# Cross-attention kernel: the running maximum turned in 32x32 blocks on VectorE and moved to the query rows by DMA

**Trace summary.** One profiled execution on the slowest core, in us unless ns is written; L12 is line 12 of the kernel. 1 busy time (PEld: TensorE's weight loads), 2 busy tenths in 40 slices (PEclk: granted clock), 3 DMA queues, 4 the chain that ended last, 5 costly groups with the idle time before them and its releaser, 6 DMA issues.

```text
span 2429.1 us, 80788 instructions
## 1 busy us (share of the span) xinstructions
PE 2359.9 (97%) x34129; PEld 1451.3 (60%) x34129; DVE 2080.3 (86%) x3171; ACT 1891.7 (78%) x3594; POOL 151.0 (6%) x409
## 2 busy tenths in 40 slices
PE   8999999999999999987999999999999999999989
PEld 3566666666666666644445666666666666666543
DVE  3799999999999999944337999999999999999354
ACT  4588888888888888954332888888888888888822
POOL 4200000000000000001000000000000000000000
PEclk9999999999999999988996999999999999999989
DMA  4311111111110000021002000000000000000000
GB/s 172 127 45 45 45 45 45 45 45 45 45 45 35 34 34 34 5 111 41 14 5 73 34 34 34 34 34 34 34 34 34 34 34 34 34 33 13 3 1 9
DMA packets 43044, 99.50 MB, mean 41 GB/s; under 512 B 7060, under 2 KB 19640, under 8 KB 42424
## 3 DMA queue, kind: packets, MB, share of 16 engines
q1 hardware_dynamic: 41192, 93.97, 10.7%
q10 hardware_dynamic: 1488, 0.34, 0.1%
HBM read 77.11 MB, written 15.74 MB: 38 GB/s over the span
## 4 chain that ended last, share of the span: by engine, by line
DVE 57%; PE 37%; ACT 2%; issue 1%; DMA 1%; POOL 1%; SPq 0%; ACTq 0%; POOLq 0%; DVEq 0%
DVE m_part L901 55%; PE ps L1216 11%; PE ps L1226 9%; PE ps L1349 5%; PE ps L1186 4%; PE ps L1357 4%; ACT probs L719 1%; PE ps L1140 1%; PE ps L1107 1%; ACT q_ring L709 1%; DVE m_neg L909 1%; PE ps L1239 1%; PE ps L1369 1%; DMA w_att<-in_wq 0%; DMA k_parts<-k_ring 0%
## 5 line engine op out<-in xcount | busy, mean ns | idle before, releaser
L901 DVE TENSOR_REDUCE m_part<-ps 128x1 f32<-128x494 f32 (+1 forms) x2774 | 1917.3, 767 | 92.4 <-PE ps L1216 80.5
L719 ACT ACTIVATE probs<-ps 128x512 f32<-128x512 f32 (+1 forms) x3264 | 1715.5, 597 | 231.9 <-PE ps L1186 192.1
L1186 PE MATMUL ps<-q_ring,k_ring 35*128 35x512 f32 x3264 | 1142.9, 447 | 3.0 <-ACT probs L719 0.4
L1216 PE MATMUL ps<-k_ring,q_ring 33*128 33x494 f32 x3328 | 1114.9, 440 | 8.5 <-DVE m_part L901 4.0
L1226 PE MATMUL ps<-probs,v_all 128*9 128x128 f32 x26112 | 919.0, 274 | 0.0
L1226 PEld LDWEIGHTS ps<-probs,v_all 128*9 128x9 f32 x26112 | 605.2, 90 | 311.2 <-issue 253.2
L1216 PEld LDWEIGHTS ps<-k_ring,q_ring 33*128 33x128 f32 x3328 | 531.7, 186 | 381.3 <-issue 202.0
L1186 PEld LDWEIGHTS ps<-q_ring,k_ring 35*128 35x128 f32 x3264 | 546.5, 184 | 49.8 <-ACT q_ring L709 26.5
L584 POOL TENSOR_SCALAR m_cut<-m_neg 128x4 bf16<-128x4 f32 x64 | 12.9, 202 | 1834.3 <-DVE m_neg L909 1804.8
L772 ACT ACTIVATE probs<-ps,b_col 128x512 f32<-128x512 f32 x32 | 20.3, 684 | 66.9 <-PE ps L1349 66.9
L1021 DVE TENSOR_TENSOR probs<-big,ps 128x512 f32<-128x512 f32 x40 | 25.0, 682 | 44.2 <-ACT probs L760 25.0
(11 more groups left out here) (147 smaller groups left out, 688.3 us busy)
## 6 DMA issues: line engine op xcount, KB each, us to landing
k_ring<-k_parts SPq DMA_DIRECT2D x372, 96.0 KB
k_ring<-k_parts SPq DMA_DIRECT2D x124, 112.2 KB
q_ring<-q_parts SPq DMA_DIRECT2D x240, 32.0 KB
big<-in_mask_t SPq DMA_DIRECT2D x10, 640.0 KB, 7.8
k_parts<-k_ring SPq DMA_DIRECT2D x12, 512.0 KB, 3.3
k_parts<-big SPq DMA_DIRECT2D x12, 512.0 KB, 3.1
o_t<-o_raw SPq DMA_DIRECT2D x254, 4.0 KB
big<-in_w SPq DMA_DIRECT2D x1, 2048.0 KB, 10.0
```

The costliest lines, as they stand in the source:

```text
L719: A(kept(n, t)[0:k, :], ps[0:k, e_bank(unit), :], ACT.Exp, scale=SCALE).then_inc(sem(f"exp_done{l}"), 1)
L901: V.tensor_reduce(m_part[:, n % 2, j:j + m], ps[:, i % MB:i % MB + m, 0:MW], AX.X, ALU.max).then_inc(sem(f"mx_done{l}"), 1)
L1186: pe.matmul(bank, k_ring[0:ROWS_EXP, koff:koff + P], q_ring[0:ROWS_EXP, qoff:qoff + HALF], start=not masked, stop=True).then_inc(sem(f"sco ...
L1216: pe.matmul(bank, q_ring[row:row + ROWS_MAX, qoff:qoff + P], k_ring[row:row + ROWS_MAX, koff:koff + MW], start=not masked, stop=True).then ...
```

**Timings so far.**

| | us |
|---|---|
| median of 3 runs | 2441.87 |
| lowest, highest | 2423.94, 2448.54 |
| profiled execution, its own time | 2431.29 |
| profiled execution, span | 2429.1 |
| TensorE busy (share of the span) | 2359.9 (97%) |
| VectorE busy | 2080.3 (86%) |
| ScalarE busy | 1891.7 (78%) |
| GpSimd busy | 151.0 (6%) |

**Reference program.**

```python
qh = (q @ Wq.T + bq).reshape(b, t, h, d).transpose(0, 2, 1, 3)
kh = (k @ Wk.T + bk).reshape(b, -1, h, d).transpose(0, 2, 1, 3)
vh = (v @ Wv.T + bv).reshape(b, -1, h, d).transpose(0, 2, 1, 3)
attn = jnp.einsum('bhtd,bhsd->bhts', qh, kh) * scale
attn = jax.nn.softmax(attn, axis=-1)
out = jnp.einsum('bhts,bhsd->bhtd', attn, vh)
...
x = x + jnp.tanh(g_xattn[0]) * _L0_xattn_ref(_layernorm(x, axis=-1), ctx_1024, ctx_1024, ...)
x = x + jnp.tanh(g_ffn[0]) * _L0_ffn_ref(_layernorm(x, axis=-1), ...)
x = x + jnp.tanh(g_xattn[1]) * _L1_xattn_ref(ctx_1024, ctx_1024, _layernorm(x, axis=-1), mask, ...)
x = x + jnp.tanh(g_ffn[1]) * _L1_ffn_ref(_layernorm(x, axis=-1), ...)
```

**Modification.** VectorE's native 32x32 block transpose takes the place of the four matmuls and the ScalarE copy. GpSimd now splits the negative maximum into two parts (high and low, `m_hl`), VectorE transposes the 128x32 tile block by block (`m_rows`) two reductions after the whole maximum, and four DMAs, one per 32 partitions, move the rows into the query tile; for all but the first half head they are issued by SyncE's queue, ahead of key groups 2 and 3. The items run 15 ahead instead of 12, and the burst of four items is burst 2 instead of burst 8 of a half head. The expert weights are loaded in half heads 2 and 4 of each layer's loop instead of ahead of the loop.

```diff
-AHEAD = 12
+AHEAD = 15
 BURST = 3
 NB = NT // BURST
 VH = 2 * H
-FULL_BURST = 8
-ROWS_AT = 16
-MPARTS = 3
+FULL_BURST = 2
+ROWS_GROUP = 2
+TURN_AFTER = 2
+SQUARE = 32
...
-    steps = [[("score", n, BURST * b + i) for i in range(BURST)] for b in range(NB)]
-    if n + 1 < VH:
-        steps[ROWS_AT - 1].append(("rows", n + 1, 0))
-    return steps
-
-
-SCORES = [("rows", 0, 0)] + [u for n in range(VH) for step in score_bursts(n) for u in step]
+    return [[("score", n, BURST * b + i) for i in range(BURST)] for b in range(NB)]
+
+
+SCORES = [u for n in range(VH) for step in score_bursts(n) for u in step]
...
-        m_left = sb("m_left", [P, 2, NPAIR])
-        m_cut = sb("m_cut", [P, NPAIR, MPARTS], BF16)
-        ident_b = sb("ident_b", [P, P], BF16)
+        m_hl = sb("m_hl", [P, 2, SQUARE], F32R)
+        m_rows = sb("m_rows", [P, 2, SQUARE])
...
+        def move_maximum(eng, n, b):
+
+            off = n % QRING * HALF
+            rows = q_ring[KR + 1:KR + 1 + PARTS, off:off + HALF].rearrange("a (p x) -> a p x", p=NPAIR)
+            eng.dma_start(rows[:, :, SQUARE * b:SQUARE * b + SQUARE].bitcast(F32),
+                          m_rows[SQUARE * b:SQUARE * b + PARTS * NPAIR, n % 2, :]).then_inc(sem("rows_in"), 16)
...
-                sp.dma_start(w1_0, a["w1_0"].rearrange("e d f -> d e f")).then_inc(sem("experts_in0"), 16)
...
+            def load_experts(l, n):
+
+                if n == 2:
+                    if l:
+                        sp.wait_ge(sem("v_proj1"), NCH)
+                        sp.wait_ge(sem("k_proj1"), NCH)
+                    sp.dma_start((w1_0, w1_1)[l], a[f"w1_{l}"].rearrange("e d f -> d e f")).then_inc(sem(f"experts_in{l}"), 16)
+                if n == 4:
+                    sp.dma_start((w2_0, w2_1)[l].rearrange("p e t d -> p (e t) d"),
+                                 a[f"w2_{l}"].rearrange("e (t f) d -> f (e t) d", f=P)).then_inc(sem(f"experts_in{l}"), 16)
+
+            def first_maximum(l):
+
+                sp.wait_ge(sem("m_turned"), l * VH + 1)
+                move_maximum(sp, 0, 0)
+                move_maximum(sp, 0, 1)
+
             def load_heads(l):
 
                 for n in range(VH - 1):
-                    if n % 2 and n // 2 + KRING < H:
-                        for g, (_, c1) in enumerate(K_GROUPS):
+                    keys_left = n % 2 and n // 2 + KRING < H
+                    for g, (_, c1) in enumerate(K_GROUPS):
+                        if g == ROWS_GROUP:
+                            sp.wait_ge(sem("m_turned"), l * VH + n + 2)
+                            for b in range(P // SQUARE):
+                                move_maximum(sp, n + 1, b)
+                        if keys_left:
                             sp.wait_ge(sem(f"scored{l}"), SCORE_AT["score", n, min(4 * c1, NT) - 1] + 1)
                             load_keys(l, n // 2 + KRING, g)
                     if n + QRING < VH:
                         sp.wait_ge(sem(f"scored{l}"), SCORE_AT["score", n, NT - 1] + 1)
                         load_queries(l, n + QRING)
                     move_out(l, n)
+                    load_experts(l, n)
...
             load_first0()
+            first_maximum(0)
...
+            first_maximum(1)
             load_heads(1)
...
-                if n:
-                    pool.wait_ge(sem(f"scored{l}"), SCORE_AT["rows", n - 1, 0] + 1)
-                of, left = m_neg[:, n % 2, :], m_left[:, :, :]
-                link(nc.gpsimd.tensor_scalar(m_cut[:, :, 0], of, 1.0, 0.0, ALU.mult, ALU.add))
-                link(nc.gpsimd.tensor_tensor(left[:, 0, :], of, m_cut[:, :, 0], ALU.subtract))
-                link(nc.gpsimd.tensor_scalar(m_cut[:, :, 1], left[:, 0, :], 1.0, 0.0, ALU.mult, ALU.add))
-                link(nc.gpsimd.tensor_tensor(left[:, 1, :], left[:, 0, :], m_cut[:, :, 1], ALU.subtract))
-                nc.gpsimd.tensor_scalar(m_cut[:, :, 2], left[:, 1, :], 1.0, 0.0, ALU.mult, ALU.add).then_inc(sem("m_parts"), 1)
-                pool.wait_ge(sem("m_parts"), l * VH + n + 1)
+                if l * VH + n > 1:
+                    pool.wait_ge(sem("m_turned"), l * VH + n - 1)
+                of, high, low = m_neg[:, n % 2, :], m_hl[:, n % 2, 0:NPAIR], m_hl[:, n % 2, NPAIR:2 * NPAIR]
+                link(nc.gpsimd.tensor_scalar(high, of, 1.0, 0.0, ALU.mult, ALU.add))
+                nc.gpsimd.tensor_tensor(low, of, high.bitcast(F32), ALU.subtract).then_inc(sem("m_low"), 1)
+                pool.wait_ge(sem("m_low"), l * VH + n + 1)
...
-            pool.wait_ge(sem("scored0"), SCORE_AT["score", VH - 1, NT - 1] + 1)
-            nc.gpsimd.memset(q_ring[KR:KR + 32, 0:2 * HALF].bitcast(F32), 0.0).then_inc(sem("row_cleared"), 1)
-            pool.wait_ge(sem("row_cleared"), 1)
...
-            def set_rows(l, unit):
-
-                _, n, _ = unit
-                off = n % QRING * HALF
-                act.wait_ge(sem(f"scored{l}"), SCORE_AT[unit] + 1)
-                A(q_ring[KR:ROWS_EXP, off:off + HALF], ps[KR:ROWS_EXP, e_bank(unit), :], ACT.Identity
-                  ).then_inc(sem(f"exp_done{l}"), 1)
...
-                set_rows(l, ("rows", 0, 0))
+                act.wait_ge(sem("m_turned"), l * VH + 1)
+                move_maximum(act, 0, 2)
+                move_maximum(act, 0, 3)
...
+            def turn_maxima(l, n):
+
+                dve.wait_ge(sem("m_low"), l * VH + n + 1)
+                if l * VH + n > 1:
+                    dve.wait_ge(sem("rows_in"), MAX_IN * (l * VH + n - 1))
+                V.transpose(m_rows[:, n % 2, :], m_hl[:, n % 2, :].bitcast(F32)).then_inc(sem("m_turned"), 1)
+
             def maxima(l):
                 dve.wait_ge(sem("constants"), 1)
+                turn_at = {}
                 for g, (i, m) in enumerate(GROUPS):
                     n, j = ITEMS[i]
                     max_group(l, g)
                     if j + m == NM:
                         whole_max(l, n)
+                        turn_at[min(g + TURN_AFTER, len(GROUPS) - 1)] = n
+                    if g in turn_at:
+                        turn_maxima(l, turn_at[g])
...
-            def turn_rows(l, n):
-
-                unit = ("rows", n, 0)
-                if SCORE_AT[unit] >= EB:
-                    pe.wait_ge(sem(f"exp_done{l}"), SCORE_AT[unit] - EB + 1)
-                pe.wait_ge(sem("m_parts"), l * VH + n + 1)
-                pe.wait_ge(sem("constants"), 1)
-                for p in range(NPAIR):
-                    mm = pe.matmul(ps[KR:KR + MPARTS, e_bank(unit), P * p:P * p + P], m_cut[:, p, :], ident_b[:, :], start=True, stop=True)
-                mm.then_inc(sem(f"scored{l}"), 1)
...
-                    pe.wait_ge(sem(f"exp_done{l}"), SCORE_AT["rows", n, 0] + 1)
+                    pe.wait_ge(sem("rows_in"), MAX_IN * (l * VH + n + 1))
...
-                for i, pair in enumerate(BURSTS[:len(FIRST_ITEMS) // 2]):
+                for i, pair in enumerate(BURSTS[:-(-len(FIRST_ITEMS) // 2)]):
...
-                        turn_rows(l, 0)
...
-                        if b == ROWS_AT - 1 and n + 1 < VH:
-                            turn_rows(l, n + 1)
```

More of the change, by code:

```diff
@@ L259, in block_kernel @@
         CTX_CHUNKS = [(0, 2 * HALF), (2 * HALF, 6 * HALF), (6 * HALF, TK)]
-        ROW_IN, SMALL_IN = 2 * 16, 16 * 11
+        ROW_IN, SMALL_IN, MAX_IN = 2 * 16, 16 * 11, (P // SQUARE) * 16
         K_IN, Q_IN, OUT_IN = 4 * 16, 4 * 16, (QG + 2) * 16
@@ L329, in setup @@
                 sp.dma_start(br_row[:, :], a["br"].partition_broadcast(P)).then_inc(sem("small_in"), 16)
-                sp.dma_start(w1_0, a["w1_0"].rearrange("e d f -> d e f")).then_inc(sem("experts_in0"), 16)
-                sp.dma_start(w2_0.rearrange("p e t d -> p (e t) d"),
-                             a["w2_0"].rearrange("e (t f) d -> f (e t) d", f=P)).then_inc(sem("experts_in0"), 16)
             def store_k(l, c0=0, c1=NCH):
@@ L545, in more_constants @@
                     link(nc.gpsimd.memset(rank[:, e:e + 1], float(E - e)))
-                link(nc.gpsimd.tensor_tensor(pick_e[:, :], ident_f[0:2 * E, 0:E], ident_f[0:2 * E, E:2 * E], ALU.add))
-                nc.gpsimd.tensor_scalar(ident_b[:, :], ident_f[:, :], 1.0, 0.0, ALU.mult, ALU.add).then_inc(sem("constants"), 1)
+                link(nc.gpsimd.memset(m_hl[:, :, :].bitcast(F32), 0.0))
+                nc.gpsimd.tensor_tensor(pick_e[:, :], ident_f[0:2 * E, 0:E], ident_f[0:2 * E, E:2 * E], ALU.add).then_inc(sem("constants"), 1)
                 pool.wait_ge(sem("constants"), 1)
@@ L727, in exp_all @@
                         for unit in step:
[L728 to L731, removed]
+                            exp_unit(l, unit)
                         if n and b == 0:
@@ L907, in whole_max @@
                 if n > 1:
-                    dve.wait_ge(sem("m_parts"), l * VH + n - 1)
+                    dve.wait_ge(sem("m_low"), l * VH + n - 1)
                 V.tensor_reduce(m_neg[:, n % 2, :], m_part[:, n % 2, :].rearrange("p (c q) -> p q c", q=NPAIR), AX.X, ALU.max, negate=True
```

(5 more changed lines are left out.)

**After the run.** Run time went up by 20.7%.

The changed kernel takes 2938.78 us (median of 6 runs, 2927.52 to 3512.43) against 2433.77 us before (6 runs, 2422.94 to 2455.18): slower by a factor of 1.2068, 95% interval 1.2006 to 1.2131. Four of its six runs lie between 2927 and 2943 us, and the factor is of these; the profiled one (3053.51 us) is one of the two longer ones. In it TensorE stood 2.43 us at the first score of layer 0, waiting for the maximum's rows, and the granted clock fell there already. Nor has the run of 3512.43 us a profile: its mean granted clock is 0.597, against 0.719 in the profiled run and 0.754 to 0.761 in the four, so it seems to have run at the low clock in part of layer 1 too.

What follows compares the result with a forecast made beforehand. VectorE was taken to set the pace in the attention loops. Saving 0.34 us in each of 62 half heads gives 21 us, less 4 us at starts and ends: 17 us less, 2425 us, range 2400 to 2450.

Steps and rivals of the forecast that it cites:

- The expert loads were and stay hidden: Expert weight loads, moved into the attention loops: claimed to stay hidden behind other work, so no time was added for them.
- it should fit, barely: Maximum's rows before the next half's first score: 6.9 us plus about 1.8; cut to issue about 4.5, landing 2 to 3.
- The strongest way to the other side: First score of each half head: four transfers 1 us late, TensorE stands, 62 us more, 2490 us; slower by over 1% 0.13.
- The steady gain: VectorE in the attention loops: net 0.34 us less for each of 62 half heads, 21 us less.
- VectorE's wait: Just after the maximum's turn, once per half head: VectorE's 0.56 us wait for TensorE was to go.
- the transpose: VectorE's added block transpose of 32 columns, each half head: about 0.15 us more, judged from a reduce of 52 columns.
- a lost pair: VectorE's reductions: 8 pairs instead of 9 per half head, a pair cheaper than two singles, counted as 0.07 us lost.
- The net of the rest, and the ends: Whole kernel: 21 us less in the half heads, 4 us lost at start and end, 17 us less in sum.
- the 4 us of the forecast: Start and end of both layers' loops: late first cut, three more items before the first score, longer end; 4 us lost.

**Why the prediction was wrong.**

The forecast was 2425 us, with 0.13 for slower by over 1%; measured are 2938.78 us.

**The main cause.** The change moved two loads of expert weights into the loop, on the same queue as the keys and the new row transfers. In layer 0 the second of them (2 MB) delays eight key transfers, the maximum's rows of half head 6 come behind these, and TensorE stands for 2.5 to 2.9 us, in all four profiles that were taken of the changed kernel with an edit elsewhere. (In the profiled run of the changed kernel itself the rows of the very first half head were late, behind twelve key transfers, by 2.43 us, and the clock fell there.) TensorE's granted clock then falls from 2.4 to 1.2 GHz, and the loop, once at 1.2 GHz, stays there until layer 0 ends: 51.0 us a half head instead of 30.1, over the 26 half heads that are left an estimated 540 us. Putting only the weight loads back ahead of the loops brought 2938.78 us to 2413.26. Putting only a wait of 3.2 us at the first score of half head 6 into the kernel before brought it from about 2430 to 2954.88 us.

**"The expert loads were and stay hidden": the step that failed.** The forecast put the move of the two weight loads into the loop at nothing. Nothing waits for the weights themselves, which are read only behind the loop; what stands behind them in the queue is waited for, and that was left out. In the kernel before, TensorE waits for no key or query transfer in layer 0's loop (110 to 1040 us), and the rows never went by DMA; now each half head has a transfer with a deadline of a few us at the tail of that queue. With the second load ahead of them the rows of half head 6 held TensorE up for 2.5 to 2.9 us, and with the loads out of the loop that wait is gone, and some 525 us with it.

**Time for the rows, "it should fit, barely".** The sum gave the transfers 2 to 3 us from issue to landing, with nothing ahead of them. That holds in the quiet half heads: in the loop of layer 1 no wait for rows is over 0.2 us. With 14 us of keys in front, themselves held back by 2 MB of weights, TensorE could use the rows only 6.7 us after the last of them was issued (276.64 and 283.31 us, in the changed kernel with its first rows moved ahead of the keys). The key loads run at about 55 GB/s, a share of 0.12 to 0.14 of the 16 DMA engines, so by an estimate the 1.6 MB of keys per head fill the queue for some 29 us of the 60 that a head takes. The page of the kernel before has 45 GB/s and a DMA share of one tenth in most slices of layer 0's loop.

**The strongest way to the other side: right in kind, wrong in price.** The forecast named late rows and TensorE standing at the first score of each half head, but priced them by the length of the wait, 1 us each time, 2490 us in all. One wait of 2.5 to 2.9 us, once, cost about 520 us. What was left out is the clock. The profile before had the signs: a clock of 0.50 around TensorE's idle of 5.33 us ahead of the loop, filling matmuls (`warm`, `keep_warm`) ahead of the loop and in its first half head, and none behind that. From the kernel before, TensorE's timeline, and a stretch with its clock (the length, busy us of each engine, then PEclk, DMA share, GB/s):

```profile
88.17 0.58 PE L1171 MATMUL ps<-ident_b,m_cut 128*3 128x128 bf16 x4 [5.33 <-POOL m_cut L588]
```

```profile
85.00:90.00 5.00, 1.83 (x8) 0.87 (x9) 0.50 (x1) 0.59 (x1) 2.62 (x7) 0.50 0.18 63
```

The Trainium skill, "TensorE: Matmul & The Clock Gate", section "HAM oscillation — how this bites in real kernels", describes waits for DMA that drop the clock again and again, each at a small cost. The fall after a wait agrees with the trace here; the cost does not, and the measurement decides: after the wait of 3.2 us put into the kernel before, the clock is 0.50 for 1160 us on end.

**Why it stays low.** With 64 full-array matmuls inserted once into the changed kernel, four half heads behind the fall, the clock rose within 18 us and was 1.0 from 523 to 1100 us (2511.26 us in all). So both levels sustain themselves in this loop, and a wait or a dense stretch switches between them. The Trainium skill, "TensorE: Matmul & The Clock Gate", section "What's actually happening", has activity release the throttle. In the kernel before with the inserted wait, TensorE counts as busy for 1160 of 1160 us at 1.2 GHz, so a row that says busy does not by itself mean that the clock rises. What in the inserted matmuls raises it, and the loop's lack, was not isolated. Nor is it settled why a wait at the very first score is mostly made good: with a wait of 2.4 us put there into the kernel before, nine runs of ten show no loss, and with the weight loads back ahead of the loops a wait of 2.3 us there was made good by 110 us, while in the profiled run of the changed kernel one of 2.43 us was not. The filling matmuls of the first half head stand there, but they were not taken away.

**The steady gain, right in sign and too small.** Per half head the forecast had 0.56 us of VectorE's wait gone, 0.15 for the transpose and 0.07 for a lost pair, 0.34 in all. Measured at full clock, in layer 1, are 0.55 us (30.63 to 30.08): the wait is gone in full, the transpose takes 0.13, and the pairs are 8 as counted. That makes 0.36; for the other 0.19 VectorE's reductions run a little closer together, since its busy time per half head is 30.05 us before and after (588.68 and 599.31 of 600 us) although it has a transpose more and one pair less. That part was not isolated. Whether the wait went with the turning matmuls and the copy, as the forecast has it, or with the three more items ahead and the burst of four at another place was not tried apart.

**The net of the rest, and the ends: 17 us, partly by luck.** With the weight loads put back the kernel takes 2413.26 us, 0.9923 of before, 17 us less than the 2430.17 us of the kernel before measured beside it (20 us less by the profiled pair). That is the 17 us that the forecast summed, but two of its terms were off and cancelled. The steady state gives 62 x 0.55 = 34 us where the forecast had 21, and the profiles agree: from the first score to the last, layer 0 takes 989.6 us (101.2 to 1090.8) instead of 1004.9 (95.5 to 1100.4), and layer 1 962.8 (1316.4 to 2279.2) instead of 980.6 (1320.5 to 2301.0), 33 us less together. The starts cost more than the 4 us of the forecast: the first score of layer 0 comes 5.7 us later, 2.28 of it TensorE's wait for the first rows, and from the end of layer 0's loop to the first score of layer 1 it is 5.6 us more (220.1 and 225.6). These are one profile of each kernel, and the start of layer 0 varies: in the profile of the kernel before with the wait in half head 6, which has the same start as the kernel before, the first score comes at 91.0 and not at 95.5 us.

**What to carry to other kernels.**

A transfer with a deadline of a few microseconds must not share its queue's engines with bulk that is issued just ahead of it: ask of each new load in a loop not only who reads it but what stands behind it, and at what rate that drains. Price a wait of TensorE of 2 to 3 us by what it does to the clock, not by its length: unless the trace shows that the loop itself regains 1.0 after a dip, a single wait may cost half of TensorE's speed in all that follows. Such a cliff is tested cheaply, by one artificial wait in the kernel that is known to be fast.

**What the runs showed of the hardware.**

- TensorE's granted clock kept either of two levels by itself in this loop. In layer 0's loop it was 1.0 for 577 us behind a dense stretch (the changed kernel) and 0.5 for 1160 us behind a wait of 3.2 us (the kernel before), at a modelled busy share of TensorE of 99.8% and 100%.
- A wait of 2.3 to 3.2 us was enough to drop it, in the changed kernel and in the one before. Inside the loop it stayed down to the end of the layer in each profile, but for the one with dense matmuls inserted later; at the first score it was back within some 10 us in two profiles (waits of 2.3 and 2.4 us), and not in a third (2.43 us).
- The key transfers drained at 53 to 55 GB/s, a DMA share of 0.12 to 0.14, while the weights just ahead of them went at about 290 GB/s; four transfers of 1 KB behind such bulk could be used only 6.7 us after the last was issued.
- VectorE's block transpose of 128x32 f32 lasts 203 ns and adds 0.13 us between its neighbours.
